# Two-network edge layer of a graph kernel: the halves of two matrix sums change places in TensorE's order, and three other engines follow

## The chip, the cores and the metric

The kernel runs on one core of one Trainium2 chip. The metric is the device time of one execution in microseconds (us), lower is better. The core's engines are TensorE (PE in the rows; its weight loads are PEld), VectorE (DVE), ScalarE (ACT), GpSimd (POOL) and SyncE (SP, which only issues transfers). Each runs its own program in order, and they wait for one another by semaphores.

## The reference

A graph of 12,500 nodes with 32 features and 212,500 edges (100,000 in both directions and one loop for each node), sorted by destination. Two layers, each followed by a residual add and a layer norm:

```
x = layernorm(x + attention(x, src, dst))           # first layer
w  = mlp(emb, fc1_w1, fc1_w2)   # 10 -> 16 -> 512 for every edge
s_t, v_t = products of (xs, xd) with w, summed over 16 inputs u
w2 = mlp(emb, fc2_w1, fc2_w2)   # 10 -> 16 -> 384 for every edge
scal, gates, vecs = products of (s_t, v_t) with w2, summed over 8 inputs u
edge_out = [tanh(scal), vecs * tanh(gates)] * edge_weight
x = layernorm(x + segment_sum(edge_out, dst))       # second layer
```

The change touches only the second layer, the edge layer: for every edge, two small networks give a weight matrix each (net A and net B below), the edge's own features are multiplied by them, and the results are added up by destination node.

## The kernel before, in words

Edges come in tiles of 128 (one on each partition), 1,664 tiles in all; `T` = 8 tiles make an item, 208 items. The edge layer is a software pipeline. Each engine has a function `body(k, b, lo)` for one iteration, which `run` calls for 4 iterations ahead of a loop, 4 in the loop (`RING` = 4, the loop goes round 50 times), and 7 behind it. In iteration i the engines work on different items: net A of item i, net B of item i - 1, the message of item i - 2, the adding up of item i - 3. `has(lo, lag)` only leaves out what doesn't exist at the ends.

What one iteration does:

- TensorE makes the weights of both networks for two tiles at a time (`weights`, `tile_weights`) into two buffers `p_w`. The eight tiles of net A are four pairs, those of net B four more, and a pair's buffer is free again when VectorE has used the pair before the last one (`w_used`).
- VectorE multiplies the weights by the edge's features (`multiply_a`, `multiply_b`, into `prod` and `prodb`). Both have two halves: half 0 holds tiles 0 to 3, half 1 tiles 4 to 7.
- The products of net A are summed over u: first 16 to 8 by an accumulating transfer that GpSimd issues for each half (`halve_a`), then 8 to 1 by TensorE (`sum_a(h, us)`, eight matmuls with the identity into `p_suma`). ScalarE copies `p_suma` to `suma`, and VectorE makes the inputs of net B from it in five mid steps.
- The products of net B are joined by VectorE (`join_b`, a half at a time) and summed by TensorE (`sum_b(h, us)`, into `p_sumb`). VectorE may write a half of `prodb` again only when TensorE has summed it (`sumb_mm`). ScalarE reads `p_sumb` into `th` and `cv`, GpSimd weighs `th` into `z` (`weigh`), and VectorE makes the message from `cv` in the steps one, two and three (`message_steps`).
- TensorE spreads the messages over a window of 128 nodes (`windows(h)`, into `p_win`), and ScalarE adds the windows to the accumulator (`add_windows`).
- For the item ahead, GpSimd gathers the source rows with one indirect transfer for each tile (`gather`), TensorE picks the destination rows (`destinations`), ScalarE splits both (`split`, into `s1` and `v1`), GpSimd makes `vr` (`along`) and VectorE `vdot`.

No planner is at work: the order on each engine is written out by hand in its `body`. TensorE executes its matmuls in that order, so one that waits holds up all behind it.

Of the kernel before, what the change touches and what calls it, by code (L numbers as in the profile page):

```python
# [819 lines left out]
def edge_layer(nc, maker, NB, NT, ACC, local, first_i, iota_n, ident, minus_p, acc, table1,  # L820
# [11 lines left out]
    with ExitStack() as st:  # L832
# [132 lines left out]
        def _(pool):  # L965
# [21 lines left out]
            def body(k, b, lo):  # L987
                i = k * RING + b
                kn, bn = k + (b + 2) // RING, (b + 2) % RING
                ahead = None if lo is None else lo + 2  # L990
                if has(lo, -2):
                    gather(kn, bn, i + 2, ahead, range(0, 2))
                if has(lo, 0):
                    halve_a(i, lo, 0)
                if has(lo, -2):
                    gather(kn, bn, i + 2, ahead, range(2, 4))
                if has(lo, 0):
                    halve_a(i, lo, 1)
                if has(lo, -2):
                    gather(kn, bn, i + 2, ahead, range(4, 5))  # L1000
                if has(lo, -1):
                    along((b + 1) % RING, i + 1, None if lo is None else lo + 1)
                if has(lo, 2):
                    weigh(b, i - 2, lo)
                if has(lo, -2):
                    gather(kn, bn, i + 2, ahead, range(5, T))
# [29 lines left out]
        def _(pe):  # L1036
# [12 lines left out]
            def body(k, b, lo):  # L1049
# [23 lines left out]
                def sum_b(h, us):  # L1073

                    if not has(lo, 2):
                        return
                    if us[0] == 0:
                        pe.wait_ge(joined_b, 2 * (i - 2) + 1 + h)
                        if past(lo, 3) and h == 0:

                            pe.wait_ge(sumb_read, 2 * (i - 2))
                    for u in us:
                        mm = pe.matmul(p_sumb[:, h * HT * OB:(h + 1) * HT * OB], ident[:], prodb[:, h, :, u, 0:OB],  # L1083
                                       start=(u == 0), stop=(u == 7))
                    if us[-1] == 7:
                        mm.then_inc(sumb_mm, 1)

                def windows(h):
# [7 lines left out]
                    if past(lo, 4):  # L1096

                        pe.wait_ge(win_added5, 2 * T * (i - 3))
                    for t in range(h * HT, (h + 1) * HT):
                        q = t % HT * F  # L1100
                        mm = pe.matmul(p_win[q:q + F, h * P:(h + 1) * P], z[:, (b - 3) % 2, t, 8:8 + F], hot[:, (b - 3) % 2, t],  # L1101
# [7 lines left out]
                sum_b(0, range(0, 4))  # L1109
                weights(6, 7, net=0)  # L1110
                sum_b(0, range(4, 8))
# [4 lines left out]
                sum_b(1, range(0, 4))  # L1116
                weights(4, 5, net=1)
                sum_b(1, range(4, 8))
                windows(0)
                windows(1)  # L1120
                weights(6, 7, net=1)
                sum_a(0, range(0, 4))
# [3 lines left out]
                sum_a(0, range(4, 8))  # L1126
# [20 lines left out]
        def _(act):  # L1147
# [23 lines left out]
            def body(k, b, lo):  # L1171
# [27 lines left out]
                if has(lo, -1):  # L1199
                    split(k + (b + 1) // RING, (b + 1) % RING, i + 1, None if lo is None else lo + 1)  # L1200
                if has(lo, -1):

                    act.wait_ge(ends_split, 4 * (i + 2))
                    act.sem_inc(ends_read, 1)
                if has(lo, 2):
# [7 lines left out]
                    act.activation(cv[:, b % 2], sumb_v[:, :, 16:48], ACT.Copy).then_inc(sumb_read, 1)  # L1213
                if has(lo, 3):


                    add_windows(lo, i, 0, bases)
# [5 lines left out]
            def add_windows(lo, i, h, bases):  # L1223
                act.wait_ge(win_mm5, 2 * (i - 2))
                for t in range(h * HT, (h + 1) * HT):
                    q = t % HT * F
                    pw, part = p_win[q:q + F, h * P:(h + 1) * P], acc[q:q + F]
# [15 lines left out]
        def _(dve):  # L1243
# [124 lines left out]
            def message_steps(b, i, lo):  # L1368
# [19 lines left out]
                return [[], [], [one, two], [three]]  # L1388

            def body(k, b, lo):  # L1390
# [3 lines left out]
                message = message_steps(b - 2, i - 2, lo) if has(lo, 2) else [[]] * 4  # L1394
# [5 lines left out]
                for n, steps in enumerate(message):  # L1400
# [78 lines left out]
```

## Time and profile before

| what | value |
|---|---|
| median of 3 runs | 6226.21 us (6223.16 to 6227.72) |
| the profiled execution, its own time | 6227.72 us |
| its span, from the first to the last instruction | 6225.9 us |
| mean granted clock of TensorE, share of full speed | 0.850 |
| busy over the span: PE, DVE, ACT, POOL | 70%, 79%, 40%, 64% |

The shares are means over two different layers: up to about 2,420 us the attention layer runs, after that the edge layer. What the change is worth has to be read in the second part. A row of a timeline gives the start in us, the duration, the engine, the line of the kernel, the operation, what it writes and reads, and in brackets how long the engine sat idle before it and what ended that. Matmuls are pipelined, so their distance from start to start tells more than their duration; the end of a duration overlaps the next start a little on the other engines too.

### The profile page before, as it was taken

The page shows a single profiled execution, that of the slowest core. Times are in us where ns is not written, and L with a number is a line of the kernel's source. Part 1 is how long each engine was busy: PE and PEld are TensorE (multiplying, and loading weights), DVE is VectorE, ACT ScalarE, POOL GpSimd, SP SyncE. Part 2 cuts the span into 40 slices and gives each one's busy share as a digit, 9 for nine tenths or more (in the row PEclk, how much of TensorE's full clock was granted, in tenths as well). Part 3 has the DMA queues.
Part 4 walks back from the last instruction along what each step waited for, and adds up shares of the span by engine and source line. Part 5 has one row for each costly group of instructions (what it writes and reads, how often), then busy time and mean ns, then how long its engine had stood idle before and what let it go on. Part 6 is the DMA issues. An engine that isn't in the chain of part 4 may idle for free. (4 is left out here: it accounts for less than half of the span.)

```text
span 6225.9 us, 133458 instructions
## 1 busy us (share of the span) xinstructions
PE 4377.3 (70%) x29794; PEld 3365.4 (54%) x29794; DVE 4891.6 (79%) x13214; ACT 2488.4 (40%) x7406; POOL 3984.4 (64%) x4166
## 2 busy tenths in 40 slices
PE   3233434333444433999999999999999999999997
PEld 2122222222222232777777777777777777777776
DVE  3365656555556666999999999999999999999995
ACT  1000000000000001666666666656666666666663
POOL 4777777777777703666666666666666666666661
PEclk9966666666666666999999999999999999999997
DMA  4222222222222206777777777777777777777772
GB/s 101 47 60 60 58 61 57 62 57 62 62 62 60 59 12 154 159 158 160 160 157 159 158 159 158 160 159 159 158 159 159 159 161 158 156 160 160 159 158 64
DMA packets 629210, 739.18 MB, mean 119 GB/s; under 512 B 383640, under 2 KB 526744, under 8 KB 626808
## 3 DMA queue, kind: packets, MB, share of 16 engines
q0 software_dynamic: 166400, 384.48, 33.6%
q1 hardware_dynamic: 462376, 350.91, 20.4%
q14 instruction: 405, 3.32, 0.2%
q8 instruction: 29, 0.48, 0.0%
HBM read 313.61 MB, written 94.20 MB: 66 GB/s over the span
## 5 line engine op out<-in xcount | busy, mean ns | idle before, releaser
L975 POOL DMA_INDIRECT source<-table,idx_b x1664 | 1697.7, 1020 | 717.8 <-issue 501.2
L458 POOL DMA_INDIRECT rows<-table,idx_c x1664 | 1612.0, 969 | 573.6 <-issue 506.8
L1083 PE MATMUL p_sumb<-prodb,ident 128*128 128x192 f32 x6656 | 1296.3, 340 | 1.1 <-DVE prodb L1286 1.1
L1046 PE MATMUL p_w<-w_part,hid 96*128 96x512 bf16 (+1 forms) x3328 | 1080.7, 367 | 296.8 <-DVE prod L1308 205.8
L1068 PE MATMUL p_suma<-prod,ident 128*128 128x192 f32 x6656 | 1188.7, 327 | 5.9 <-DMA prod<-prod 5.7
L528 PE MATMUL win<-hot,rows 128*35 128x128 f32 x3328 | 644.9, 373 | 762.5 <-DVE hot L764 739.8
L1083 PEld LDWEIGHTS p_sumb<-prodb,ident 128*128 128x128 f32 x6656 | 1156.0, 199 | 32.3 <-issue 7.5
L1068 PEld LDWEIGHTS p_suma<-prod,ident 128*128 128x128 f32 x6656 | 1116.2, 191 | 57.2 <-DMA prod<-prod 7.4
L528 PEld LDWEIGHTS win<-hot,rows 128*35 128x35 f32 x3328 | 497.3, 158 | 978.9 <-issue 622.4
L1308 DVE TENSOR_TENSOR prod<-p_w,v 128x384 f32<-128x384 f32 x1664 | 847.9, 555 | 0.0
L776 DVE TENSOR_TENSOR acc<-acc,win 35x128 f32 x1664 | 465.3, 280 | 468.3 <-issue 254.8
L983 POOL DMA_DIRECT2D prod<-prod x416 | 410.6, 987 | 646.7 <-DVE prod L1308 587.8
L1046 PEld LDWEIGHTS p_w<-w_part,hid 96*128 96x128 bf16 x3328 | 309.2, 98 | 847.0 <-DVE prod L1308 601.3
L1356 DVE TENSOR_TENSOR prodb<-p_w,in_b 128x384 f32<-128x384 f32 x832 | 458.8, 551 | 164.1 <-PE p_sumb L1083 163.1
L1301 DVE TENSOR_TENSOR prod<-p_w,s 128x512 f32<-128x512 f32 x832 | 573.3, 689 | 5.9 <-PE p_suma L1068 5.9
L764 DVE TENSOR_SCALAR hot<-p_a,local,ex_e 128x128 f32<-128x128 f32 x1664 | 538.5, 397 | 0.0
L1188 ACT ACTIVATE absd<-iota_n,local 128x128 f32<-128x128 f32 x1664 | 508.9, 388 | 5.2
L1363 DVE TENSOR_TENSOR prodb<-p_w,vt 128x192 f32<-128x192 f32 x1664 | 510.4, 349 | 0.0
L1231 ACT ACTIVATE acc<-p_win,acc 32x1 f32 x1664 | 420.7, 253 | 87.7 <-PE p_win L1101 50.9
L1233 ACT ACTIVATE acc<-p_win 32x127 f32 x1664 | 417.7, 251 | 0.0
L1305 DVE TENSOR_TENSOR prod<-p_w,vdot 128x256 f32<-128x256 f32 x832 | 350.0, 421 | 0.0
L1360 DVE TENSOR_TENSOR prodb<-p_w,in_b 128x256 f32<-128x256 f32 x832 | 345.6, 415 | 0.0
(173 smaller groups left out, 4048.2 us busy)
## 6 DMA issues: line engine op xcount, KB each, us to landing
prod<-prod POOLq DMA_DIRECT2D x416, 768.0 KB
dst_row<-local_d SPq DMA_DIRECT2D x208, 512.0 KB, 3.7
hid<-hid_d SPq DMA_DIRECT2D x208, 384.0 KB
hid_d<-high SPq DMA_DIRECT2D x312, 128.0 KB
nodes<-parts_d SPq DMA_DIRECT2D x1664, 24.0 KB
rows<-table,idx_c POOLq DMA_INDIRECT x1664, 2.5
hid_d<-middle SPq DMA_DIRECT2D x208, 128.0 KB
source<-table,idx_b POOLq DMA_INDIRECT x1664
```

Source lines behind the costliest of these rows:

```text
L458: pool.indirect_dma_start(rows[:, s, t], None, table, bass.IndirectOffsetOnAxis(ap=idx_c[:, s, t:t + 1], axis=0)).then_inc(rows_landed[s][ ...
L528: mm = pe.matmul(win[h][0:R0, j * P:(j + 1) * P], rows[:, s, b * T + t], hot[:, b % 2, t], start=True, stop=True)
L764: dve.tensor_scalar(hot[:, b % 2, t], p_iota, local[:, bass.ds(i * T + t, 1)], ex_e[:, b * T + t:b * T + t + 1], ALU.is_equal, ALU.mult).t ...
L776: dve.tensor_tensor(acc[:, bass.ds(bases[t], P)], acc[:, bass.ds(bases[t], P)], win[t // 4][0:R0, t % 4 * P:(t % 4 + 1) * P], ALU.add).the ...
L975: pool.indirect_dma_start(source[:, b, t], None, table1, bass.IndirectOffsetOnAxis(ap=idx_b[:, b, t:t + 1], axis=0)).then_inc(source_lande ...
L1046: pe.matmul(p_w[t // 2 % 2][:, t % 2, 0:cols.stop - cols.start], hid[:, (b - net) % RING, t // HT, net, t % HT * P:(t % HT + 1) * P], w_pa ...
L1068: mm = pe.matmul(p_suma[:, h * HT * OA:(h + 1) * HT * OA], ident[:], prod[:, h, u], start=(u == 0), stop=(u == 7))
L1083: mm = pe.matmul(p_sumb[:, h * HT * OB:(h + 1) * HT * OB], ident[:], prodb[:, h, :, u, 0:OB], start=(u == 0), stop=(u == 7))
L1188: act.activation(absd[:, t], iota_n[:], ACT.Abs, bias=local[:, bass.ds((i - 2) * T + t, 1)]).then_inc(abs_done, 1)
L1301: dve.tensor_tensor(o[:, :, :, 0:16], pw[:, :, 0:256].rearrange("p t (u o) -> p t u o", u=16), s1[:, r, t:t + 2].unsqueeze(3).to_broadcast ...
L1308: dve.tensor_tensor(o[:, j, :, 24:48].rearrange("p u (k o) -> p u k o", k=3), pw[:, j, 384:512].rearrange("p (u o) -> p u o", u=16).unsque ...
L1363: dve.tensor_tensor(q[:, j, :, 24:48].rearrange("p u (k o) -> p u k o", k=3), pw[:, j, 320:384].rearrange("p (u o) -> p u o", u=8).unsquee ...
```

## The change

Only the order within an iteration changes, on five places, with the semaphore counts that go with it.

- TensorE: `sum_b(1)` moves to the start of the body (between the net A weights), where it belongs to item i - 2, whose half was joined at the end of the iteration before. `sum_b(0)` moves to the end of the body and works on item i - 1, joined in this same iteration. `sum_a(0)` is done whole, behind the weights of tiles 4 and 5 of net B. `windows(0)` and `windows(1)` are apart from one another.
- `p_win`: both halves of the windows use the same columns, so `windows(1)` waits until ScalarE has added the first half.
- ScalarE: `th` and `cv` are read ahead of `split` and no longer behind it.
- VectorE: message steps one and two stand behind the first pair of net B (before: the third), step three behind the third pair (before: the fourth).
- GpSimd: three gathers ahead of the first `halve_a` (before: two), two between, `weigh` ahead of the second `halve_a`.

```diff
@@ gpsimd body
                 if has(lo, -2):
-                    gather(kn, bn, i + 2, ahead, range(0, 2))
+                    gather(kn, bn, i + 2, ahead, range(0, 3))
                 if has(lo, 0):
                     halve_a(i, lo, 0)
                 if has(lo, -2):
-                    gather(kn, bn, i + 2, ahead, range(2, 4))
+                    gather(kn, bn, i + 2, ahead, range(3, 5))
+                if has(lo, 2):
+                    weigh(b, i - 2, lo)
                 if has(lo, 0):
                     halve_a(i, lo, 1)
-                if has(lo, -2):
-                    gather(kn, bn, i + 2, ahead, range(4, 5))
                 if has(lo, -1):
                     along((b + 1) % RING, i + 1, None if lo is None else lo + 1)
-                if has(lo, 2):
-                    weigh(b, i - 2, lo)
...
@@ tensor, sum_b
-                    if not has(lo, 2):
+                    if not has(lo, 1 + h):
                         return
                     if us[0] == 0:
-                        pe.wait_ge(joined_b, 2 * (i - 2) + 1 + h)
-                        if past(lo, 3) and h == 0:
-
-                            pe.wait_ge(sumb_read, 2 * (i - 2))
+                        pe.wait_ge(joined_b, 2 * i - 1 - h)
+                        if past(lo, 2) and h == 0:
+
+                            pe.wait_ge(sumb_read, 2 * (i - 1))
@@ tensor, windows
-                    if past(lo, 4):
-
-                        pe.wait_ge(win_added5, 2 * T * (i - 3))
+                    if past(lo, 4) or h:
+
+                        pe.wait_ge(win_added5, 2 * T * (i - 3) + h * T)
...
@@ tensor body
                 weights(4, 5, net=0)
-                sum_b(0, range(0, 4))
+                sum_b(1, range(0, 4))
                 weights(6, 7, net=0)
-                sum_b(0, range(4, 8))
+                sum_b(1, range(4, 8))
                 weights(0, 1, net=1)
                 if has(lo, -1):
                     destinations(k + (b + 1) // RING, (b + 1) % RING, i + 1, None if lo is None else lo + 1)
                 weights(2, 3, net=1)
-                sum_b(1, range(0, 4))
+                windows(0)
                 weights(4, 5, net=1)
-                sum_b(1, range(4, 8))
-                windows(0)
+                sum_a(0, range(0, 8))
+                weights(6, 7, net=1)
                 windows(1)
-                weights(6, 7, net=1)
-                sum_a(0, range(0, 4))
+                sum_b(0, range(0, 4))
                 if has(lo, -1):
                     for t in range(2):
                         tile_weights(k + (b + 1) // RING, (b + 1) % RING, i + 1, None if lo is None else lo + 1, t, 0)
-                sum_a(0, range(4, 8))
+                sum_b(0, range(4, 8))
@@ scalar body: split and its two lines move from ahead of th and cv to behind them
...
@@ scalar, add_windows
-                act.wait_ge(win_mm5, 2 * (i - 2))
+                act.wait_ge(win_mm5, 2 * (i - 3) + h + 1)
@@ vector, message_steps and body
-                return [[], [], [one, two], [three]]
+                return [[one, two], [], [three]]
...
-                for n, steps in enumerate(message):
+                for n, steps in enumerate(message + [[]]):
                     if has(lo, 1):
                         multiply_b(b - 1, i - 1, i, lo, 2 * n)
                         if n == 2:
                             join_b(i, lo, 0)
```

## Rows read from the trace of the kernel before

**Rows 1.** Stretches: length, busy time (instructions) of PE, PEld, DVE, ACT, POOL, clock, DMA.
```profile
3000.00:4000.00 1000.00, 924.60 (x6719) 734.40 (x6715) 940.43 (x2409) 614.83 (x1905) 639.69 (x673) 0.98 0.73 159
```

**Rows 2.** Waits, 3500 to 5250 us: total, times, longest.
```profile
DVE prodb L1356 <- PE p_sumb L1083: 78.4, 98, 1.8
```

**Rows 3.** VectorE's timeline from 4010 us, with the loop's end, and near the kernel's end.
```profile
4010.97 0.68 DVE L1301 TENSOR_TENSOR prod<-p_w,s 128x512 f32<-128x512 f32 x1
...
4014.68 0.22 DVE L1322 TENSOR_TENSOR in_b<-suma 128x64 f32<-128x64 f32 x1
...
4019.76 0.55 DVE L1356 TENSOR_TENSOR prodb<-p_w,in_b 128x384 f32<-128x384 f32 x1
...
4021.08 0.55 DVE L1356 TENSOR_TENSOR prodb<-p_w,in_b 128x384 f32<-128x384 f32 x1
...
4022.98 0.56 DVE L1356 TENSOR_TENSOR prodb<-p_w,in_b 128x384 f32<-128x384 f32 x1 [0.50 <-PE p_sumb L1083]
...
4024.32 0.68 DVE L1286 TENSOR_TENSOR prodb<-prodb 128x512 f32<-128x512 f32 x1
4024.91 0.35 DVE L1374 TENSOR_TENSOR msg<-cv,vec_s 128x192 f32<-128x192 f32 x1
...
4025.58 0.55 DVE L1356 TENSOR_TENSOR prodb<-p_w,in_b 128x384 f32<-128x384 f32 x1
...
4028.28 0.68 DVE L1301 TENSOR_TENSOR prod<-p_w,s 128x512 f32<-128x512 f32 x1
...
4069.00 0.23 DVE L1322 TENSOR_TENSOR in_b<-suma 128x64 f32<-128x64 f32 x1 [0.88 <-ACT suma L1179]
...
6140.89 0.68 DVE L1286 TENSOR_TENSOR prodb<-prodb 128x512 f32<-128x512 f32 x1
```

**Rows 4.** TensorE's timeline in the same iteration, and near the kernel's end.
```profile
4023.70 1.47 PE L1068 MATMUL p_suma<-prod,ident 128*128 128x192 f32 x8
4025.00 0.60 PE L1046 MATMUL p_w<-w_part,hid 96*128 96x512 bf16 x2
4025.43 1.46 PE L1068 MATMUL p_suma<-prod,ident 128*128 128x192 f32 x8
...
4027.27 2.77 PE L1068 MATMUL p_suma<-prod,ident 128*128 128x192 f32 x16
...
6141.63 4.61 PE L1083 MATMUL p_sumb<-prodb,ident 128*128 128x192 f32 x25 [1.10 <-DVE prodb L1286]
```

**Rows 5.** ScalarE's timeline, a plain iteration and the first of a loop.
```profile
4030.15 0.49 ACT L1179 ACTIVATE suma<-p_suma 128x384 f32<-128x384 f32 x1 [0.73 <-PE p_suma L1068]
...
4035.75 0.26 ACT L1156 ACTIVATE s<-source 128x64 f32<-128x64 f32 x1 [1.55 <-PE p_dst L1137]
...
4068.36 0.49 ACT L1179 ACTIVATE suma<-p_suma 128x384 f32<-128x384 f32 x1 [2.94 <-issue]
...
4075.44 0.26 ACT L1156 ACTIVATE s<-source 128x64 f32<-128x64 f32 x1 [2.94 <-DVE prodb L1363]
...
4077.22 0.28 ACT L1212 ACTIVATE th<-p_sumb 128x128 f32<-128x128 f32 x1 [0.84 <-PE p_sumb L1083]
4077.40 0.38 ACT L1213 ACTIVATE cv<-p_sumb 128x256 f32<-128x256 f32 x1
```

**Rows 6.** Stretches of 1 us in which the clock falls and rises (columns as rows 1).
```profile
4053.00:4054.00 1.00, 0.44 (x2) 0.20 (x3) 1.00 (x3) 0.80 (x4) 0.71 (x1) 1.00 1.00 197
4054.00:4055.00 1.00, 1.00 (x5) 1.00 (x5) 0.97 (x4) 0.14 (x1) 0.59 (x1) 0.68 1.16 201
4055.00:4056.00 1.00, 1.00 (x4) 1.00 (x4) 1.00 (x4) 0.00 (x0) 0.69 (x2) 0.50 0.83 156
...
4057.00:4058.00 1.00, 1.00 (x5) 1.00 (x5) 0.17 (x1) 0.00 (x0) 0.64 (x1) 0.62 1.11 227
```

**Rows 7.** GpSimd's timeline: the two accumulating transfers of an iteration.
```profile
4015.34 1.01 POOL L983 DMA_DIRECT2D prod<-prod  x1 [1.79 <-DVE prod L1308]
...
4019.73 0.99 POOL L983 DMA_DIRECT2D prod<-prod  x1 [0.73 <-DVE prod L1308]
```

More of the change, by code:

```diff
@@ L1095, in windows @@
                         pe.wait_ge(hot_done, i - 2)
-                    if past(lo, 4):
-                        pe.wait_ge(win_added5, 2 * T * (i - 3))
+                    if past(lo, 4) or h:
+                        pe.wait_ge(win_added5, 2 * T * (i - 3) + h * T)
                     for t in range(h * HT, (h + 1) * HT):
                         q = t % HT * F
-                        mm = pe.matmul(p_win[q:q + F, h * P:(h + 1) * P], z[:, (b - 3) % 2, t, 8:8 + F], hot[:, (b - 3) % 2, t],
+                        mm = pe.matmul(p_win[q:q + F, 0:P], z[:, (b - 3) % 2, t, 8:8 + F], hot[:, (b - 3) % 2, t],
                                        start=True, stop=True, tile_position=(0, q))
@@ L1198, in body @@
                         min_val=0, max_val=ACC - P)
[L1199 to L1204, printed above, removed]
                 if has(lo, 2):
@@ L1213, in body @@
                     act.activation(cv[:, b % 2], sumb_v[:, :, 16:48], ACT.Copy).then_inc(sumb_read, 1)
+                if has(lo, -1):
+                    split(k + (b + 1) // RING, (b + 1) % RING, i + 1, None if lo is None else lo + 1)
+                if has(lo, -1):
+                    act.wait_ge(ends_split, 4 * (i + 2))
+                    act.sem_inc(ends_read, 1)
                 if has(lo, 3):
@@ L1223, in add_windows @@
             def add_windows(lo, i, h, bases):
-                act.wait_ge(win_mm5, 2 * (i - 2))
+                act.wait_ge(win_mm5, 2 * (i - 3) + h + 1)
                 for t in range(h * HT, (h + 1) * HT):
                     q = t % HT * F
-                    pw, part = p_win[q:q + F, h * P:(h + 1) * P], acc[q:q + F]
+                    pw, part = p_win[q:q + F, 0:P], acc[q:q + F]
                     if past(lo, 4) or t >= HT:
@@ L1393, in body @@
                 mid = mid_steps(b - 1, i - 1, lo) if has(lo, 1) else [[]] * 4
-                message = message_steps(b - 2, i - 2, lo) if has(lo, 2) else [[]] * 4
+                message = message_steps(b - 2, i - 2, lo) if has(lo, 2) else [[]] * 3
                 for n in range(4):
```

## The prediction

> **What bounds the kernel now.** I read the stretches first. The edge layer (2,420 us to the end) is the steady half of the run: in it VectorE is busy 94% and TensorE 92% of the time, ScalarE and GpSimd 61 to 64% [rows 1]. Second, the list of waits: VectorE has one wait of weight there, the third pair of net B (L1356) on the sum in `p_sumb`, 78.4 us in 98 waits, one in each iteration [rows 2]. That is 0.80 us an iteration, 166 us over 208; and 98 iterations in a stretch of 1,750 us are 17.86 us each, or 71.43 us for a loop of four.
>
> Third, one iteration on VectorE. I call the four pairs of net A A0 to A3 and those of net B B0 to B3. A0 starts at 4010.97, the next A0 at 4028.28: 17.31 us. The first mid step is at 4014.68, B0 at 4019.76, B1 at 4021.08, B2 at 4022.98 after 0.50 us of waiting, the join of half 0 at 4024.32, the message steps at 4024.91, B3 at 4025.58 [rows 3]. Without the 0.50 the iteration is 16.81. VectorE is the bound, save for what it waits.
>
> Two more losses come once a loop. After the branch ScalarE restarts late (2.94 us "issue" before `suma`), and the mid step waits 0.88 us for it [rows 3, 5]. And once in some four iterations TensorE's granted clock falls from 2.4 to 1.2 GHz for about 3.4 us, after a stretch in which it was busy 0.44 us of one [rows 6]; that time the wait before B2 is the longest, 1.8 us, 1.3 more [rows 2]. A mean clock of 0.98 over 1,000 us [rows 1] is (0.02 x 1,000)/(0.5 x 3.4), about 12 such falls in 56 iterations.
>
> **The change, part by part.** No arithmetic is added; every move is one of order.
>
> *The wait removed.* `sum_b(1)` of an item moves from behind the net-B weights of B1 and B2 to the start of the iteration, behind A2's and A3's weights, and `sum_b(0)` of the next item comes in at the end. B2 then waits for a sum that ended several us before. Saved: 0.50 us in a plain iteration, 1.8 in one with the clock fall.
>
> *The wait added.* `sum_b(0)` now stands at the end of TensorE's body and needs VectorE's join of half 0 of the same iteration, made only behind B2. Queued behind it on TensorE, in order, are the weights of the next A0, the rest of `sum_b(0)`, the weights of A1 and all of `sum_a(1)`. For that waits ScalarE's `suma` copy, and for the copy the mid steps behind A1. This is a ring once round an iteration:
>
> VectorE, mid step to end of the join: 4014.68 to 4021.08 is 6.40; the two message steps, now behind B0, 0.67 (4024.91 to 4025.58); B1 1.32, as B0 (4019.76 to 4021.08); B2 and the join 4022.98 to 4024.32 plus 0.68, 2.02. Sum 10.41 [rows 3].
>
> TensorE and ScalarE, join to mid step: release 0.05 or so, as at the kernel's end where this very wait shows (join 6140.89 plus 0.68, matmul 6141.63); half of `sum_b(0)` 1.30, with 0.10 more as my estimate for a start from rest; weights 0.43; the other half 1.30; weights of A1 0.43 (4023.70, 4025.00, 4025.43) [rows 3, 4]. `sum_a(1)` to the start of the copy 2.88 (4027.27 to 4030.15); the copy 0.49; to the mid step 0.15 (4068.36 plus 0.49, 4069.00) [rows 3 to 5]. Sum 7.13.
>
> The ring is 17.54 us, longer than VectorE's own 16.81: VectorE waits 0.73 us at the mid step where it waited 0.50 at B2. A plain iteration loses 0.23 us. Bounds: 16.81 if the ring has slack that I miss, 17.8 if each step is 0.05 worse.
>
> *`sum_a(0)` whole, behind B2's weights.* It needs the accumulating DMA of half 0, issued 4.37 us after A0 (4015.34) [rows 7], and starts some 1.7 us after B0 (B0's 1.32 and a weight pair), which is at 8.79 + 0.73 + 1.7 = 11.2, 6.9 us after the issue. The same DMA for half 1, issued at 4019.73, had landed by 4027.27, in at most 7.54 us [rows 4, 7]. At worst it is 0.6 us late; `sum_b(0)` waits about as long for the join anyway. Cost 0 to 0.2; I take 0.
>
> *ScalarE: `th` and `cv` ahead of `split`.* The message steps, now behind B0, need `cv`. In a plain iteration `split` starts 5.60 us after `suma` (4030.15, 4035.75); `th` takes its place and `cv` ends 0.56 later: 6.16. VectorE asks for it 0.49 + 0.15 + 5.08 + 1.32 = 7.04 after `suma` starts: hidden, with 0.88 to spare. In the iteration behind the branch the same stretch takes 7.08 (4068.36, 4075.44), so `cv` ends at 7.64: 0.6 us late [rows 3, 5]. Behind that wait stand B1 and B2, and so the join. Cost 0.6 a loop, bounds 0 and 0.9. In exchange the late restart goes: ScalarE's last window adds end before the next `sum_a(1)` does by more than the 2.94, so the 0.88 is saved.
>
> *GpSimd, SP, and one window buffer.* `weigh` goes ahead of the second accumulating DMA and can hold it until `cv`, about 2.5 us later than now. That half is needed only in the next iteration, over 7.54 us after the issue: nothing. The gathers fetch two items ahead, so three ahead of the first DMA instead of two cost nothing (1.79 us of idle stand before it now [rows 7]). SP's order stays; its `dst_row` load follows `hot_n`, two items ahead. `windows(1)` now waits until ScalarE has emptied `p_win` after `windows(0)`, a whole `sum_a(0)` earlier: nothing, unless ScalarE is over 1 us later than I have it. If that cover goes, the delay enters the ring one for one.
>
> *The clock.* TensorE's thinnest stretch, from B0's weights to B2's, has now only the destination sums and half the windows in it, for some 4 us. The rows show the clock at half rate after such a stretch in one iteration of four or five, not in each [rows 6]. If it falls now, `sum_a(0)` runs in it: up to 1.7 us lost of 3.4, less about 0.6 of waiting for the join: 1.1 on the ring. I keep one fall a loop: 1.1; bounds none and two. The Trainium skill, TensorE: Matmul & The Clock Gate, section "A second HAM failure mode: psum-queue depth-cycling", warns that frequent short idles between groups of matmuls make the clock go down and up again and again; by that rule it would fall in each iteration (rival c). The trace of before agrees in part: it falls again and again, but in one iteration of four or five.
>
> *Sum for a loop of four.* 4 x 17.54 + 0.6 + 1.1 = 71.86 against 71.43: 0.43 us more, 22 us over 52 loops. The profiled execution took 6227.7 us (span 6225.9), 1.5 above the median of 6226.2. 6228 + 22 = 6250.
>
> **The rivals.**
> (a) The wait simply goes, and TensorE has room for the rest. For: it is idle 8% of the time, about 1.3 us an iteration [rows 1]. Against: the ring, whose every term is a row. The 166 us [rows 2] would be saved: 6061.
> (b) Faster by the clock: TensorE's work is spread otherwise and the clock doesn't fall, or only where it waits for the join. Then a loop is 70.76, 0.67 less: 6193. It decides as soon as less than about 0.7 us a loop is lost to it. Against: the thin stretch becomes longer.
> (c) The clock falls in each iteration: 4 x (17.54 + 1.1) + 0.6 = 75.2, 3.7 more a loop: 6420. Against: today's gap comes in each iteration and the clock falls in one of four or five.
> (d) No net effect: what `cv` and the clock cost comes to about the 1.27 us by which 4 x 17.54 lies under 71.43: 6226 plus or minus 12.
>
> **How the numbers follow.** A measurement of this kernel can tell about 0.2% (12 us). Forecast, the ring with its two extras: 0.46, its own range 6235 to 6300. (a) 0.06, (b) 0.20, (c) 0.08, (d) 0.20. The range of 6185 to 6310 takes in (b), (d) and the forecast with two falls in some loops, and leaves out (a) and most of (c). Faster 0.26, same 0.20, slower 0.54.
>
> **What would show it.** Right: the wait of L1356 on `p_sumb` is gone; L1322 waits for ScalarE's `suma` in nearly every iteration, some 0.7 us; TensorE waits for the join (L1286) ahead of `sum_b(0)`; L1374 waits for `cv` once a loop; plain iterations of 17.5 us. Wrong: L1322 without a wait and iterations near 16.8 (the ring is shorter than I have it), or a new wait of TensorE for the DMA of half 0 or for ScalarE's window adds; or a granted clock that falls in other than one iteration of four or five.

## The result and the profile after

The changed kernel takes 6378.99 us (median of 4 runs, 6377.78 to 6380.2) against 6226.28 of the kernel before (4 runs): ratio 1.0246, 95% interval 1.0228 to 1.0264. It is slower by 152.7 us. The forecast was 6250, range 6185 to 6310: the direction was right, the size far too small.

First the stretch that answers to [rows 1], same columns, of the changed kernel:

```profile
3000.00:4000.00 1000.00, 887.16 (x6479) 735.20 (x6479) 916.74 (x2322) 589.15 (x1834) 613.54 (x648) 0.96 0.72 153
```

TensorE's matmuls, VectorE, ScalarE and GpSimd all do less in the same time, VectorE 917 us of 1,000 where it had 940. So it is waiting. Which waits, the list for 3500 to 5250 us says (the stretch of [rows 2]; columns: us in total, times, longest):

```profile
ACT suma L1176 <- PE p_suma L1066: 385.8, 95, 4.8
POOL z L1015 <- ACT cv L1204: 347.4, 93, 4.6
ACT th L1203 <- issue: 261.0, 94, 3.0
DVE in_b L1319 <- ACT suma L1176: 86.0, 94, 1.7
PE p_sumb L1081 <- DVE prodb L1283: 44.0, 56, 1.0
DVE msg L1371 <- ACT cv L1204: 41.9, 92, 0.7
PEld p_suma L1066 <- DMA prod<-prod: 22.4, 52, 1.2
```

The wait of [rows 2] is gone. In its place VectorE waits at the mid step for `suma` in nearly every iteration, as forecast; also, in every iteration and not once a loop, for `cv` ahead of the message (0.46 us each). GpSimd waits 3.7 us in each iteration for `cv` (`z` is the weighing), and every second iteration TensorE's weight load for `sum_a(1)` waits for the accumulating transfer.

One iteration on VectorE (columns as in [rows 3]):

```profile
4027.82 0.23 DVE L1319 TENSOR_TENSOR in_b<-suma 128x64 f32<-128x64 f32 x1 [1.00 <-ACT suma L1176]
...
4032.90 0.55 DVE L1353 TENSOR_TENSOR prodb<-p_w,in_b 128x384 f32<-128x384 f32 x1
...
4034.68 0.36 DVE L1371 TENSOR_TENSOR msg<-cv,vec_s 128x192 f32<-128x192 f32 x1 [0.37 <-ACT cv L1204]
4035.07 0.45 DVE L1376 TENSOR_TENSOR msg<-msg,cv 128x192 f32<-128x192 f32 x1
...
4038.10 0.68 DVE L1283 TENSOR_TENSOR prodb<-prodb 128x512 f32<-128x512 f32 x1
...
4045.85 0.23 DVE L1319 TENSOR_TENSOR in_b<-suma 128x64 f32<-128x64 f32 x1 [0.66 <-ACT suma L1176]
```

and the other three engines in the same 18 us, first TensorE, then ScalarE, then GpSimd (they answer to [rows 4, 5, 7]):

```profile
4038.83 1.57 PE L1081 MATMUL p_sumb<-prodb,ident 128*128 128x192 f32 x8 [0.75 <-DVE prodb L1283]
...
4042.34 2.57 PEld L1066 LDWEIGHTS p_suma<-prod,ident 128*128 128x128 f32 x16 [0.28 <-DMA prod<-prod]
4042.40 2.81 PE L1066 MATMUL p_suma<-prod,ident 128*128 128x192 f32 x16
```

```profile
4027.30 0.49 ACT L1176 ACTIVATE suma<-p_suma 128x384 f32<-128x384 f32 x1 [4.41 <-PE p_suma L1066]
...
4030.29 1.06 ACT L1191 ACTIVATE hot<-absd 128x1024 f32<-128x1024 f32 x1
4034.09 0.28 ACT L1203 ACTIVATE th<-p_sumb 128x128 f32<-128x128 f32 x1 [2.75 <-issue]
4034.27 0.38 ACT L1204 ACTIVATE cv<-p_sumb 128x256 f32<-128x256 f32 x1
...
4045.33 0.49 ACT L1176 ACTIVATE suma<-p_suma 128x384 f32<-128x384 f32 x1 [3.73 <-PE p_suma L1066]
```

```profile
4034.91 0.40 POOL L1015 TENSOR_TENSOR z<-th,weight_s 128x128 f32<-128x128 f32 x1 [3.55 <-ACT cv L1204]
4035.42 0.98 POOL L983 DMA_DIRECT2D prod<-prod  x1
```

Two rings can be read off these rows. A ring is a chain of waits that comes back to its own start one iteration later; its length is the least that an iteration can take.

- **The ring of the join**, the forecast's: mid step 4027.82, message 4034.68 (6.86), end of the join 4038.78 (4.10), next mid step 4045.85 (7.07). Sum 18.03, where the prediction had 17.54.
- **A ring through the accumulating transfer**, which the prediction didn't have: `suma` 4027.30, end of `cv` 4034.65, weighing 4034.91, transfer of half 1 issued behind it at 4035.42, `sum_a(1)` 7.0 us later at 4042.40, the next `suma` 4045.33. Also 18.03.

Both pass through `cv`, and what makes `cv` late stands in ScalarE's rows: 2.75 us of idle "issue" between `hot` and `th`. There ScalarE's program loads the eight window bases into registers (from 4030.36, for 1.80 us) and behind the load stand 16 more register instructions for these values (1.80 us, to 4033.97); `th` and `cv` come behind all of them. The views don't list register instructions as rows; their records in the trace, over 192 iterations, give these lengths of the load:

| ScalarE's register load of the window bases | loads | mean us | packets of the accumulating transfer in flight, mean |
|---|---|---|---|
| before, iterations not behind the branch | 144 | 0.55 | 0 |
| before, iterations behind the branch | 48 | 1.74 | 16 |
| after | 192 | 1.81 | 16 |
| after with the load at the start of the body | 192 | 0.55 | 0 |

The 16 register instructions take 1.8 to 1.9 us in every row. Before, the load ended ahead of the transfer of half 0. After, `suma` comes some 2.2 us later against the start of A0 (medians 1.88 and 4.05), and the load falls into that transfer. The rows behind the branch in [rows 5] were the warning: there the same stretch was already 1.5 us longer.

Over 192 iterations of the edge layer the mean is 18.53 us (before 17.85), from the starts of A0. The granted clock fell in 74 of them (before 44), each time to half rate for some 3.4 us.

### The profile page after: what moved, and what is told of

Its sections match the earlier page's. It is cut to its first block and busy times, and to the rows that moved or that the text cites. A ratio compares the mean times of both kernels' runs of the same rounds, so it can differ in the third digit from the quotient of the medians.

```text
span 6381.8 us, 134058 instructions
## 1 busy us (share of the span) xinstructions
PE 4374.8 (69%) x29794; PEld 3474.2 (54%) x29794; DVE 4933.3 (77%) x13214; ACT 2474.8 (39%) x7406; POOL 3983.7 (62%) x4166
## 5 line engine op out<-in xcount | busy, mean ns | idle before, releaser
L1066 PE MATMUL p_suma<-prod,ident 128*128 128x192 f32 x6656 | 1300.5, 354 | 21.3 <-DMA prod<-prod 20.8
L1081 PE MATMUL p_sumb<-prodb,ident 128*128 128x192 f32 x6656 | 1241.1, 329 | 99.2 <-DVE prodb L1283 99.1
L1066 PEld LDWEIGHTS p_suma<-prod,ident 128*128 128x128 f32 x6656 | 1212.6, 209 | 85.1 <-DMA prod<-prod 55.6
L1081 PEld LDWEIGHTS p_sumb<-prodb,ident 128*128 128x128 f32 x6656 | 1111.5, 190 | 241.1 <-DVE prodb L1283 96.3
L1044 PE MATMUL p_w<-w_part,hid 96*128 96x512 bf16 (+1 forms) x3328 | 973.5, 358 | 340.7 <-DVE prodb L1360 219.2
L1044 PEld LDWEIGHTS p_w<-w_part,hid 96*128 96x128 bf16 x3328 | 325.8, 98 | 588.3 <-DVE prodb L1360 310.1
L1015 POOL TENSOR_TENSOR z<-th,weight_s 128x128 f32<-128x128 f32 x208 | 84.2, 405 | 794.6 <-ACT cv L1204 790.8
L1176 ACT ACTIVATE suma<-p_suma 128x384 f32<-128x384 f32 x208 | 102.2, 491 | 867.1 <-PE p_suma L1066 867.1
```

Source lines behind the costliest of these rows:

```text
L1044: pe.matmul(p_w[t // 2 % 2][:, t % 2, 0:cols.stop - cols.start], hid[:, (b - net) % RING, t // HT, net, t % HT * P:(t % HT + 1) * P], w_pa ...
L1066: mm = pe.matmul(p_suma[:, h * HT * OA:(h + 1) * HT * OA], ident[:], prod[:, h, u], start=(u == 0), stop=(u == 7))
```

## The experiments

Fifteen kernels besides the changed one. "Undisturbed" is the third or fourth iteration of a loop with no fall of the clock in it or in the one before; its length is their median (17.37 before, 17.99 after).

| kernel | us | ratio to before, 95% interval | clock falls in 192 iterations |
|---|---|---|---|
| after | 6378.99 | 1.0246 (1.0228 to 1.0264) | 74 |
| after, load at the start of the body | 6425.53 | 1.0320 (1.0303 to 1.0337) | 95 |
| after, message steps back | 6377.95 | 1.0245 (1.0228 to 1.0262) | 79 |
| after, join of half 0 early | 6385.79 | 1.0255 (1.0237 to 1.0272) | 79 |
| after, both of these | 6376.32 | 1.0243 (1.0226 to 1.0260) | 79 |
| after, weighing back | 6350.36 | 1.0195 (1.0178 to 1.0212) | 74 |
| after, weighing and message back | 6184.34 | 0.9932 (0.9916 to 0.9949) | 31 |
| the same, join early | 6195.88 | 0.9948 (0.9931 to 0.9964) | 37 |
| the same (join not early), windows side by side | 6139.15 | 0.9856 (0.9840 to 0.9873) | 49 |
| the same, load behind `cv` | 6137.45 | 0.9860 (0.9831 to 0.9889) | 43 |
| before, TensorE's new order alone | 6104.38 | 0.9796 (0.9779 to 0.9812) | 33 |
| the same, join early | 6175.21 | 0.9915 (0.9898 to 0.9931) | 47 |
| the same (join not early), weighing early | 6670.15 | 1.0720 (1.0703 to 1.0738) | 110 |
| the same (weighing not early), load behind `cv` | 6131.10 | 0.9850 (0.9834 to 0.9867) | 33 |
| after, load behind `cv` | 6300.27 | 1.0119 (1.0102 to 1.0136) | 61 |
| after, load behind `cv` and weighing back | 6240.01 | 1.0022 (1.0013 to 1.0032) | 44 |

**First theory: one ring, that of the join.** Four kernels tried to shorten it.

```diff
 # ScalarE: the register load at the start of the body
+                    _, bases = nc.values_load_multi_w_load_instructions(first_i[...], ...)
                     act.wait_ge(suma_mm, 2 * i)
...
-                    _, bases = nc.values_load_multi_w_load_instructions(first_i[...], ...)
```

> Changed kernel with one edit: ScalarE loads its window bases into registers at the start of its body, where it waits 3.7 to 4.4 us for the sum of net A, and no longer between the one-hot and th. Ring theory (the ring from the mid step over the join, sum_b(0), sum_a(1) and the suma copy back to the mid step sets the iteration; cv comes late because the register load stands ahead of it): the wait of the message step on cv, 0.45 us an iteration in the changed kernel, goes to 0, and since it is part of the ring the iteration falls from 18.5 to about 18.0 us: 6280 to 6300 us in all. Rival (TensorE's own work and clock set the iteration, VectorE's waits only fill its slack): the wait moves to the mid step and the time stays at 6375 to 6385 us.

Missed: 6425.53. The load did shrink to 0.55 us and the wait for `cv` went, but in the iteration behind the branch load and register instructions, some 2.4 us, now stand ahead of `suma` ("issue" before `suma` up to 6.6 us), and ScalarE's window adds then waited for the windows, 250.6 us in 186 waits. This kernel moved a cost and settled nothing on the ring.

```diff
 # VectorE: the message steps at their old place
-                return [[one, two], [], [three]]
+                return [[], [], [one, two], [three]]
...
```

> Changed kernel with one edit: VectorE's message steps go back to where they were (one and two behind the third pair of net B and the join of half 0, step three behind the fourth). Ring theory: the stretch from the mid step to the join loses the message steps (0.67) and the wait on cv (0.45), the ring falls from 18.0 to about 16.85 us and VectorE's own 16.8 becomes the bound; with the falls of the clock an iteration of about 17.2 us, 6100 to 6130 us in all, faster than the kernel before. Rival (TensorE's own work and clock set the iteration): VectorE's order changes nothing, 6280 us or more.

```diff
 # VectorE: the join of half 0 behind B1
-                        if n == 2:
+                        if n == 1:
                             join_b(i, lo, 0)
```

> Changed kernel with one edit: the join of half 0 stands behind the second pair of net B, whose tiles complete that half, and no longer behind the third. Ring theory: the ring is shorter by that pair (1.3 to 1.4 us), about 16.6; VectorE's own 16.8 is the bound, plus what is left of the wait on cv (0 to 0.45): iterations of 17.0 to 17.3, 6060 to 6130 us in all; no wait on suma at the mid step in most iterations. Rival (TensorE's own work and clock): TensorE's matmuls are the same in number and order, so 6300 us or more.

Both edits together:

> Both edits to the changed kernel: message steps where they were before the change, and the join of half 0 behind the second pair of net B. Ring theory: the ring is about 15.5 us, 1.3 under VectorE's own 16.8, so that it takes up most of a fall of the clock too: iterations of 16.8 to 17.0, 6030 to 6060 us in all. Rival (TensorE's own work and clock): 6280 us or more.

All three missed: 6377.95, 6385.79 and 6376.32, within 10 us of the changed kernel, though the ring of the join became shorter by about 1 us, in the last by more (the message steps 0.67 and their wait 0.46; the pair B2 1.32, less 0.38 by which the moved join became longer, 1.06 for 0.68). The theory of one ring falls. The rival, that TensorE's own work and clock set the iteration, forecast just this; it is ruled out only further down, by 6184 and 6104 where it had 6340 or more. The last of them shows what holds instead; its waits and its iteration on GpSimd, TensorE and ScalarE:

```profile
PEld p_suma L1066 <- DMA prod<-prod: 67.7, 60, 2.1
PE p_suma L1066 <- DMA prod<-prod: 39.3, 53, 1.6
```

```profile
4047.32 0.40 POOL L1015 TENSOR_TENSOR z<-th,weight_s 128x128 f32<-128x128 f32 x1 [3.52 <-ACT cv L1204]
4047.84 0.98 POOL L983 DMA_DIRECT2D prod<-prod  x1
...
4054.77 2.87 PE L1066 MATMUL p_suma<-prod,ident 128*128 128x192 f32 x16 [0.49 <-DMA prod<-prod]
```

```profile
4039.81 0.49 ACT L1176 ACTIVATE suma<-p_suma 128x384 f32<-128x384 f32 x1 [4.25 <-PE p_suma L1066]
...
4046.70 0.38 ACT L1204 ACTIVATE cv<-p_sumb 128x256 f32<-128x256 f32 x1
...
4057.76 0.49 ACT L1176 ACTIVATE suma<-p_suma 128x384 f32<-128x384 f32 x1 [3.62 <-PE p_suma L1066]
```

Here the transfer ends TensorE's wait: `suma` 4039.81, `cv` till 4047.08, weighing, issue 4047.84, `sum_a(1)` 4054.77, `suma` 4057.76. A ring of 17.95 without the join in it.

**Second theory: two rings of the same length.** Then cutting the transfer's alone gives little, cutting both gives much.

```diff
 # GpSimd: the weighing back behind the second transfer and along
-                if has(lo, 2):
-                    weigh(b, i - 2, lo)
                 if has(lo, 0):
                     halve_a(i, lo, 1)
                 if has(lo, -1):
                     along((b + 1) % RING, i + 1, None if lo is None else lo + 1)
+                if has(lo, 2):
+                    weigh(b, i - 2, lo)
```

> Changed kernel with one edit: GpSimd's weigh goes back behind the second accumulating DMA (halve_a of half 1) and along. Two-ring theory: beside the join ring there is a second one of nearly the same length, from the suma copy over the register load, cv and weigh to that DMA (issued behind weigh), sum_a(1) and the next suma copy, 17.9 to 18.0 us by the traces; each edit so far cut only one of the two. Here the second is cut and the join ring, with its wait on cv, stays at 18.0: undisturbed iterations still 18.0, 6340 to 6380 us in all, and TensorE no longer waits for the DMA of half 1. Theory of one ring (the DMA ring alone sets the iteration): 17.5 or less, under 6260 us. Rival (TensorE's own work and clock): 6370 to 6385 us.

Met: 6350.36. TensorE's wait for the transfer falls to 1.9 us in 5 waits; the wait for `cv` ahead of the message stays (42.1 us).

With the message steps back too:

> Changed kernel with two edits: weigh back behind the second accumulating DMA, and VectorE's message steps back where they were before the change. Two-ring theory: the DMA ring is cut and the join ring is 16.85 us, so VectorE's own 16.8 is the bound in undisturbed iterations; a fall of the clock still enters the ring in full (1.1 to 1.7 us, in one iteration of two and a half to four): 17.2 to 17.4 on average, 6090 to 6150 us in all. Rival (TensorE's own work and clock set the iteration): 6340 us or more, as in the other kernels.

6184.34: both rings cut, 195 us less, and 0.7% faster than the kernel before, which carries the theory; but 34 above the range. Undisturbed iterations stay at 17.21, with a row that is new at this weight:

```profile
PEld p_win L1099 <- ACT acc L1230: 29.4, 81, 0.5
```

With the join early as well:

> The last kernel with one more edit: the join of half 0 behind the second pair of net B. Two-ring theory: no ring over 15.6 us is left, and 1.3 us of each fall of the clock is taken up by the slack: 16.8 to 17.1 us an iteration, 6030 to 6080 us in all, faster than the kernel before by 2 to 3%. Rival (TensorE's own work and clock): 6340 us or more.

Missed: 6195.88, undisturbed iterations still 17.20. The join isn't what holds there.

**TensorE's order by itself.** The kernel before, and of the change only TensorE's body with `sum_b`'s counts; `sum_b(1)` at the start as in the change, both windows side by side in their own columns ahead of `sum_a(0)`; the other engines as before. The net B part of the body:

```diff
 # kernel before, TensorE's body
                 weights(2, 3, net=1)
-                sum_b(1, range(0, 4))
+                windows(0)
+                windows(1)
                 weights(4, 5, net=1)
-                sum_b(1, range(4, 8))
-                windows(0)
-                windows(1)
+                sum_a(0, range(0, 8))
                 weights(6, 7, net=1)
-                sum_a(0, range(0, 4))
+                sum_b(0, range(0, 4))
```

> Kernel before with only TensorE's order changed (sum_b(1) early, sum_b(0) late, sum_a(0) whole; both windows behind the second pair of net B); ScalarE, GpSimd, VectorE and the window buffer as before. Two-ring theory: the DMA ring does not exist (weigh stands behind that DMA), the message steps are not in the join ring, which is 16.85 us; 17.1 to 17.4 us an iteration, 6070 to 6150 us in all, faster than before by 1 to 2.5%. Rival (TensorE's order itself is what costs): 6340 us or more.

Met: 6104.38, the fastest of all, 2.0% under the kernel before. Undisturbed iterations are 16.76, VectorE's own 16.81 within 0.1; the mid step waits in 37 of some 100 iterations only. With the message in its old place the join's ring has the slack to run beside VectorE's work.

Two kernels on top of it:

> The kernel before with TensorE's new order alone, and with the join of half 0 one multiply earlier (behind B1 instead of B2). In the run with the order alone no undisturbed iteration lost anything on TensorE (16.72 us, VectorE's own work) and in_b waited for suma 37 times, 17.7 us in 1750. Theory: join early gives the path join, sums, in_b some 2.6 us of room, which takes up part of what a clock fall or the loop's branch costs there: 6060 to 6100. Rival: those delays reach VectorE by another way (the weights it multiplies), and nothing changes: 6095 to 6115.

Missed by both theories: 6175.21, slower by 71. Undisturbed iterations grew from 16.76 to 17.15. Rows of the stretch around the early join, VectorE, GpSimd:

```profile
4082.39 0.61 DVE L1362 TENSOR_TENSOR prodb<-p_w,vt 128x192 f32<-128x192 f32 x2
...
4082.54 0.93 POOL L1026 TENSOR_TENSOR vr<-v,vec_s 128x384 f32<-128x384 f32 x1
...
4083.04 0.99 DVE L1285 TENSOR_TENSOR prodb<-prodb 128x512 f32<-128x512 f32 x1
...
4083.34 0.94 POOL L1017 TENSOR_TENSOR z<-th,weight_s 128x128 f32<-128x128 f32 x1
```

The join takes 0.99 us where it takes 0.68 otherwise, and the weighing 0.94 where it takes 0.40. The join meets `vr`, which GpSimd began before it here, and the weighing, which comes behind `vr`, meets the join. In 188 of 192 iterations the join ends 0.55 to 0.56 us after `vr`, and the weighing 0.25 to 0.26 after the join: so `vr` holds up the join, and the join the weighing. The join's 0.31 is most of the 0.39; over all 192 iterations it is longer by 0.47 on average.

The weighing moved ahead of the second transfer, with nothing else of the change:

```diff
 # kernel before with TensorE's order, GpSimd
+                if has(lo, 2):
+                    weigh(b, i - 2, lo)
                 if has(lo, 0):
                     halve_a(i, lo, 1)
...
-                if has(lo, 2):
-                    weigh(b, i - 2, lo)
```

> The kernel before with TensorE's new order alone (6104 us), and of the rest of the change only GpSimd's weighing ahead of the second half's transfer. Theory: this one move closes the ring through the accumulating transfer by itself: suma to the end of cv 8.45 (from that run), weighing and issue about 1.3, landing about 6.9, sum_a(1) and the copy 2.95 (from the changed kernel), together 19 to 19.6 us in place of 16.7: 6400 to 6600, with TensorE waiting for that transfer before sum_a(1). Rival: the transfer is late only because the message and the join are late too; then with those at their old places it stays hidden, and the time is 6100 to 6150.

6670.15: above the range, on the theory's side by far and against the rival. This one line costs 566 us where `cv` is late (here it still stands behind the split). GpSimd's iteration shows it:

```profile
4044.12 0.40 POOL L1017 TENSOR_TENSOR z<-th,weight_s 128x128 f32<-128x128 f32 x1 [4.98 <-ACT cv L1212]
4044.64 0.99 POOL L983 DMA_DIRECT2D prod<-prod  x1
...
4063.65 0.40 POOL L1017 TENSOR_TENSOR z<-th,weight_s 128x128 f32<-128x128 f32 x1 [5.94 <-ACT cv L1212]
```

The ring is 19.53 there, and the mean of 192 iterations 19.97. The clock fell 110 times in them; what the falls add isn't shown.

**The 17.2: a third ring?** The kernel with weighing and message back, and both windows side by side in their own columns.

```diff
 # TensorE's body; and p_win[q:q + F, h * P:(h + 1) * P] again, ScalarE waiting for both windows
                 windows(0)
+                windows(1)
                 weights(4, 5, net=1)
                 sum_a(0, range(0, 8))
                 weights(6, 7, net=1)
-                windows(1)
                 sum_b(0, range(0, 4))
```

> The changed kernel with the weighing back behind the second half's transfer and the message steps back (6184 us by itself, undisturbed iterations 17.17), and besides with both windows back side by side, each in its own columns, before sum_a(0), and ScalarE waiting for both. Theory: the 17.17 is a third ring, through the columns of p_win that the two windows share (suma, the split, add_windows(0), windows(1), sum_b(0), sum_a(1), suma); without it undisturbed iterations come down to VectorE's own 16.7 to 16.8, and the time to 6080 to 6125. Rival: it is ScalarE's new order (th and cv ahead of the split) that delays the weights; then iterations stay at 17.2 and the time at 6170 to 6200.

The iterations decide for the theory: undisturbed 16.77 instead of 17.21, and the wait of `p_win` for `acc` is gone from the list. The time, 6139.15, lies 14 us above the range; the clock fell in 49 iterations instead of 31. Why it falls more often there is open.

**The load by itself.** What was left: is the slow load really what turns 17.54 into 18.03?

```diff
 # ScalarE: the register load behind cv (its bases are first used by add_windows)
-                    _, bases = nc.values_load_multi_w_load_instructions(first_i[...], ...)
...
                     act.activation(th[:, b % 2], sumb_v[:, :, 0:16], ACT.Tanh).then_inc(sumb_read, 1)
                     act.activation(cv[:, b % 2], sumb_v[:, :, 16:48], ACT.Copy).then_inc(sumb_read, 1)
+                    _, bases = nc.values_load_multi_w_load_instructions(first_i[...], ...)
```

> The changed kernel with ScalarE's register load of the 8 window bases behind cv instead of ahead of th. Theory: the load (1.8 us in nearly each iteration) is what makes cv late; without it ahead, the ring through the accumulating transfer is 18.0 less 1.8, some 16.2, the message no longer waits for cv (0.45 in each iteration), and what is left is the join ring as forecast, 17.5 us: 6230 to 6290. Rival: the load only fills time that ScalarE would wait anyway (for the sums of half 0, which th and cv read), and iterations stay at 18.0: 6360 to 6390.

6300.27: 79 us less, 10 above the range. The rival falls: undisturbed iterations are 17.51, the wait for `cv` is gone from the message, and TensorE waits for the transfer 5 times in place of 52. The move took the 16 register instructions along with the load: `cv` ends 4.54 us after the start of `suma`, where it was 7.43 in the changed kernel, so the transfer's ring lost some 2.9 us and not 1.8. One thing new: the mid step L1332, which is on the ring, takes 0.50 us on average where it takes 0.35. GpSimd and VectorE in one iteration:

```profile
4032.74 0.40 POOL L1015 TENSOR_TENSOR z<-th,weight_s 128x128 f32<-128x128 f32 x1 [1.87 <-ACT cv L1200]
4032.84 0.51 DVE L1332 TENSOR_TENSOR vt_r<-vt,vec_s 128x192 f32<-128x192 f32 x1
```

The weighing now falls on this step: it begins 0.1 us earlier and keeps its 0.40, and the step ends 0.2 us after it (in 180 of 192 iterations). And with the weighing back as well:

> The changed kernel with the load behind cv and the weighing back behind the second half's transfer too. Theory: with the load out of the way the transfer's ring (16.2) is shorter than the join ring (17.5), so this gives the same as the load moved alone: within 15 us of that run. Rival: transfer and weighing still hold one another, and this is faster than that run by over 30 us.

6240.01, 60 us under the run before: here the rival's number came, the weighing ahead of the transfer still costs something when its ring is slack. But the transfer isn't what holds it: L1332 is 0.35 us again (0.15 over 208 iterations is 31 us of the 60), and the clock falls 44 times instead of 61. This is the forecast's kernel, so to speak: the ring of the join with no other wait of weight on VectorE. Its waits, its stretch as in [rows 1], and its iteration on VectorE:

```profile
DVE in_b L1319 <- ACT suma L1176: 77.2, 97, 1.5
...
PEld p_suma L1066 <- DMA prod<-prod: 2.4, 7, 0.5
```

```profile
3000.00:4000.00 1000.00, 904.27 (x6731) 750.14 (x6730) 940.67 (x2411) 610.34 (x1909) 620.38 (x673) 0.98 0.74 159
```

```profile
4035.24 0.23 DVE L1319 TENSOR_TENSOR in_b<-suma 128x64 f32<-128x64 f32 x1 [0.61 <-ACT suma L1176]
...
4041.64 0.35 DVE L1371 TENSOR_TENSOR msg<-cv,vec_s 128x192 f32<-128x192 f32 x1
...
4044.95 0.68 DVE L1283 TENSOR_TENSOR prodb<-prodb 128x512 f32<-128x512 f32 x1
```

Mid step to message 6.40, message to end of join 3.99, and undisturbed 7.03 to the next mid step: 17.42, where the prediction had 6.40, 4.01 and 7.13. VectorE's busy time and the clock are those of [rows 1].

Moving the load on top of the two fast kernels:

> The kernel before with TensorE's new order alone (6104 us) and the load behind cv. There undisturbed iterations are VectorE's own 16.7 and the message never waited for cv. Theory: nothing to gain, 6090 to 6115. Rival: cv was late behind clock falls and the branch, and it is faster by over 15 us.

> The changed kernel with weighing, message steps and windows back (6139 us, undisturbed iterations 16.76, but more clock falls than the run with TensorE's order alone) and the load behind cv. Theory: ScalarE's order with the weights' split behind the load and th and cv makes the split 2 us later than in the run with TensorE's order alone, which shows in disturbed iterations; with the load behind cv it is still ahead of the split, so nothing changes: 6125 to 6150. Rival: it is the late cv, and it comes to 6100 to 6115.

6131.10 and 6137.45. The second was expected so. The first is slower than the 6104 without the move (the ratios' intervals don't touch), which neither theory had. It shows behind the loop's branch: there an iteration without a fall takes 17.99 us, against 17.44 without the move; why stays open.

## Why the prediction was right and where it was wrong

Load and weighing together make a square:

| | weighing behind the transfer | weighing ahead of it (the change) |
|---|---|---|
| load behind `cv` | 6240.01 | 6300.27 |
| load ahead of `th` (the change) | 6350.36 | 6378.99 |

The forecast of 6250 stands in the upper left corner, the changed kernel in the lower right.

- **The ring of the join: right,** mechanism and size. 17.54 forecast, 17.42 where nothing is added to it. VectorE waits at L1319 for `suma` as said, and TensorE for the join, in the changed kernel in 56 of 94 iterations. That 6240 lies so near 6250 is in part luck: in the upper left kernel an iteration with a fall is 1.07 us longer (forecast 1.1), but the one behind it is longer too, by 0.3 to 0.4, while the ring is 0.12 shorter than forecast and the iteration behind the branch loses some 0.3, not 0.6.
- **"`th` and `cv` ahead of `split`: 0.6 a loop, bounds 0 and 0.9": the step that failed first.** It took the stretch from `suma` to `split` of a plain iteration, 5.60, and let it stand while `suma` itself moved. In that stretch lies the register load, which takes 0.55 us there and 1.8 beside the accumulating transfer. `cv` ended 7.35 us after `suma` in the iteration shown, not 6.16, and VectorE waited 0.46 in every iteration. On average mid step to message is 6.94 and message to join 4.10, against 6.40 and 3.99 in the upper left kernel: 0.65 an iteration, 135 us over 208 of the 139 that lie between the two. With the weighing back alone (lower left) they are 6.93 and 4.00: the late `cv` is 0.53 an iteration, 2.1 a loop where 0.6 was put, and 110 us, which is the left column's difference. The other 0.1 is L1376, 0.46 instead of 0.36, held up by the weighing (4034.91 and 4035.07 above). That the load became longer, by 1.26 us, covers the 1.19 by which `cv` ends later than forecast; no run has a short load at that place, so this part is read from the rows and not tested.
- **"`weigh` ahead of the second transfer: nothing": wrong.** The prediction had over 7.54 us left between issue and need. But in its rows 7.54 is the whole stretch from the issue at its old place to `sum_a(1)` (4019.73 to 4027.27), so an issue 2.5 us later left some 5, and the transfer took 7.0 in the iteration shown. Nor did it ask what the wait itself hangs on: ScalarE comes to `cv` only behind `suma`, and `suma` waits for that very transfer: a ring, of 18.03 us. In the changed kernel it hides behind the join's, so undoing it alone gives 29 us, of which L1376 is some 21. With the message steps back it is what holds: there undoing it gives 194 us (6377.95 to 6184.34), and where `cv` stayed behind the split it cost 566. The 60 us with the load out of the way are not the ring: L1332 and the falls of the clock go with most of them.
- **"One window buffer: nothing": hidden, not absent.** It is a third ring of 17.2, under the other two in the changed kernel, and the bound as soon as they were cut.
- **`sum_a(0)` behind its transfer: 0 to 0.2, right.** Of the changed kernel's 52 waits for the transfer 5 are there, 1.7 us in all; with TensorE's order alone there are 54, 0.2 us each.
- **The clock: one fall a loop was too few** (74 in 192, before 44), but this went with the other waits: with the two steps undone it is 44 again. The falls are no large part of the 152.7: undisturbed iterations alone are 0.62 longer than before (17.99 and 17.37), 129 us over 208. Rival (c), 6420 for a fall in each iteration, is nearest in size and wrong in cause. The rule behind it, in the Trainium skill, TensorE: Matmul & The Clock Gate, section "A second HAM failure mode: psum-queue depth-cycling", has the clock go down and up with frequent short idles; the rows agree in direction only, 1 iteration in 2.6.
- **Rival (a), the wait simply goes: wrong for this change, but nearly had by a part of it.** TensorE's new order alone gave 6104. The message steps ahead of the join are 0.67 of the ring; without them, and with `cv` not asked for so early, the ring comes down to VectorE's own work: from the mid step to the end of the join it is 9.74 us there, and with the 7.03 behind it in the upper left kernel 16.77.

Rivals (b) and (d) had the ring and bet on the clock alone; neither came.

Open: why the clock falls more in some of the fast kernels than in others, and the 27 us that the late load cost on top of TensorE's order. Of the 60 us, 31 are L1332, and 17 falls at some 1.4 us each, an estimate from the upper left kernel, are 24.

## What to carry to other kernels

When an instruction moves ahead of a transfer's issue, follow what it waits for back to its origin; if that passes through the same transfer an iteration earlier, a ring is closed, and its length counts, not the slack of one transfer. Durations taken from one place of the schedule hold only while their neighbours stay: a stretch that the trace shows at two lengths (5.60 and 7.08 here) asks what else was running in the longer one. And where cutting one ring moves nothing, look for a second of the same length before giving the first up; only cutting both shows what either is worth.

## What the runs showed of the hardware

- ScalarE's register load of eight values took 0.55 us with no packet of the accumulating transfer in flight (336 loads) and 1.74 to 1.88 on average with some 16 in flight (432 loads), in four kernels: before, after, and after with the load moved to the start and behind `cv`. SP's register load took 0.53 us without such packets and 1.44 on average with 12 or more (117 loads of the changed kernel). That the packets are the cause is not shown; in these 768 loads the two go together without an exception.
- An operation of VectorE that reads two operands from SBUF and one of GpSimd hold each other up: the join 0.99 for 0.68 behind `vr`, the weighing 0.94 for 0.40 behind the join, L1332 0.50 for 0.35 and L1376 0.46 for 0.36 behind the weighing. The Trainium skill, SBUF — State Buffer, section "🔬 SBUF: two separate sides", says that the two engines share a pair of ports, which the one that starts first holds for a whole instruction. The rows agree for the most part: the one held up ends a fixed time after the other, 0.55 to 0.56 us for the join behind `vr` and 0.25 to 0.26 for the weighing behind the join. In 27 of the 192 iterations, though, the join's record begins 0.4 us ahead of `vr`'s, and it is still the join that is held up.
- Behind the loop's branch ScalarE's next instruction came 3.7 us after it (median of 48 loops, kernel before), which shows as 2.94 us of "issue" before `suma` [rows 5]. With the register load and its 16 register instructions right behind the branch it was 3.9, and their 0.55 and 1.9 us came on top, up to 6.6 us of "issue" in all.
